# State-space block of a two-layer decoder kernel: skip term, bias product, order of a step, and the order of the first loads

## The chip, the cores and the metric

One core of a Trainium2 chip runs the whole program in one launch. The metric is device time in microseconds (us), from the start to the end of the execution. TensorE (PE), VectorE (DVE), ScalarE (ACT), GpSimd (POOL) and SyncE (SP) each run their own list of instructions. They wait for each other only where the program says so, by semaphores. DMA transfers run beside them.

## The reference

The input `x` is 32 batches of 128 tokens of 128 channels, fp32, with a second input of 77 context tokens for each batch. Six blocks follow each other, each computing `x = x + block(layernorm(x))`: a time-mix block (with a channel mix), an attention over the context, a mixture of 8 experts, a state-space block, a second attention, and a quantised feed-forward block. Two of them matter here: the first, because the program starts with it, and the fourth, which is

```
nx = layernorm(x, ln1_g, ln1_b);  x_proj, gate = split(nx @ in_W + in_b)
mixed = depthwise_conv3(x_proj) + dw_b
dt = softplus(mixed @ dt_W + dt_b);  bt = tanh(mixed @ b_W + b_b);  ct = tanh(mixed @ c_W + c_b)
a = -exp(a_log)
each step of time:  state = exp(dt*a) * state + dt * bt * mixed
                    y = (ct * state + d_skip * mixed) * sigmoid(gate)
x2 = x + y @ out_W + out_b
return x2 + gelu(layernorm(x2, ln2_g, ln2_b) @ f1_W + f1_b) @ f2_W + f2_b
```

## The kernel before, in words

All activations stay in SBUF. Work goes in chunks of 4 batches (512 columns), so there are 8 chunks; a turn `it` of a loop (4 of them, `NIT`) has two chunks, `p` = 0 and 1, each with buffers of its own. Every engine's order is written by hand. The helper `skewed` (L326) runs stages in one step per chunk: a stage given with the number 3 handles in step n the chunk n+3, one given with -1 handles chunk n-1, and within a step the stages run in the order in which they are listed. A step is thus a short list of instructions on each engine, and a stage that comes late in the list waits behind the earlier ones. The blocks of the program are separated by barriers (`nc.Block`): no engine starts the next block before all of them, SP included, have reached the end of this one.

**Loading (`load_block`, L374).** SP issues the two halves of `x` (L386), each with a semaphore of its own. ScalarE's queue issues `pack`, the table of all weights and vectors (L390: 128 rows of 5432 words), then `rows` (L391) and `b_proj` (L392), all on one semaphore, `loaded`. Then comes a barrier (L381), and the time-mix block (L401) starts. In it VectorE takes statistics of `x` (L182), starting with the first half; ScalarE loads a table (L580), waits for `loaded` and prepares weights (L582 to L599); after the statistics come the small instructions of a double normalisation, in turn on VectorE and ScalarE (L187 to L230), and then the first normalised chunks (L236), which TensorE transposes (L288).

**State-space block, first stage (convolution stage).** For each chunk: VectorE normalises (L236), TensorE transposes (L288), ScalarE copies to `hT` with scale and bias (L301), TensorE makes the two input projections (L1728, `inputs`), ScalarE evicts them as `xp` and `sigmoid(gate)` (L1672, L1674), VectorE runs the convolution (L1590, L1592, L1594, `conv`), TensorE makes three products of the result (L1735, `selective`), ScalarE evicts them (L1678, L1681, L1683), and VectorE makes three gate products (L1600, L1602, L1604, `gates`). The order of a step is: on TensorE `inputs` of chunk n+2, `selective` of chunk n, transposes of chunk n+3; on ScalarE the same three; on VectorE normalise n+3, `conv` n+1, `gates` n-1. L1602 leaves `mixed * d_skip * sigmoid(gate)`, the skip term, in `mix`; L1604 leaves `ct * sigmoid(gate)` in `gt`.

**State-space block, second stage (scan stage).** ScalarE computes softplus in three instructions (L1693, L1695, L1697), the decay (L1702), and the normalised residual (L257). VectorE computes dt and u (L1611, L1613), scans over time (L1618), multiplies the state by `gt` into `yT` (L1621), adds TensorE's result to the residual (L1627) and takes statistics (L318); in a step these are chunk n+1 for L1611 and L1613, chunk n for L1618 and L1621, and chunk n-2 for the last two. L1621 waits until TensorE has used the `yT` of two chunks before. TensorE's `out` makes for each of 4 batches three accumulating products of 128 columns: the skip term times `out_W` (L1747), a row of ones times the bias row (L1748), and `yT` times `out_W` (L1749). An fp32 product is two records in the profile, each with its weight load. After the last chunk the second normalisation starts (L187 again).

Of the kernel before, what the change touches and what calls it, by code (L numbers as in the profile page):

```python
# [10 lines left out]
ALU = mybir.AluOpType  # L11
AX = mybir.AxisListType

B, T, C = 32, 128, 128
S = 77
CH = 4
NCH = B // CH
W = CH * T
NIT = NCH // 2
H, HD = 16, 8  # L20
GH = H // 4
E, HID = 8, 512
# [8 lines left out]
           "bq", "bk", "bv", "m_ln1_g", "m_ln1_b", "in_b0", "in_b1", "dw0", "dw1", "dw2", "dw_b", "dt_b",  # L31
           "b_b", "c_b", "a_log", "d_skip", "m_ln2_g", "m_ln2_b", "f1_b0", "f1_b1"]
LAYOUT = ([(n, 1) for n in VECTORS] +
          [("b_fc", E * 4), ("head_mask", GH), ("rank", E), ("ident", 128), ("causal", S),
           ("WkT", C), ("WvT", C), ("WrT", C), ("WoT", C), ("WkeyT", 512), ("WrecT", C), ("WvalT", 4 * C),
           ("qT0", C), ("kT0", C), ("vT0", C), ("oT0", C), ("qT1", C), ("kT1", C), ("vT1", C), ("oT1", C),
           ("router", 32), ("in_W", 2 * C), ("dt_W", C), ("b_W", C), ("c_W", C), ("out_W", C),
           ("f1_W", 2 * C), ("f2_W", 2 * C), ("gate", 3 * C), ("up", 3 * C), ("down", 3 * C)])
AT, NPACK = {}, 0
for _n, _w in LAYOUT:  # L40
    AT[_n] = (NPACK, _w)
    NPACK += _w

ROWS = ["bo0", "m_out_b", "f2_b", "bo1"]

# [27 lines left out]
class Memory:  # L73
# [51 lines left out]
    def bank(self, i):  # L125
        return self.ps[:, i * W:(i + 1) * W]
# [194 lines left out]
def chunk(buf, it, p):  # L321

    return buf[:, bass.ds((it * 2 + p) * CH, CH), :]
# [50 lines left out]
def load_block(nc, mem, ctx, x, pack, rows, b_proj):  # L374


    def sem(n):
        return ctx.enter_context(nc.semaphore(n))

    x_loaded, loaded = [sem("x_loaded0"), sem("x_loaded1")], sem("loaded")  # L380
    with nc.Block() as block:  # L381
        @block.sync
        def _(sp):
            for h in range(2):
                at = slice(h * B // 2, (h + 1) * B // 2)
                sp.dma_start(mem.x[:, at, :], x[at].rearrange("b t c -> t b c")).then_inc(x_loaded[h], 16)  # L386

        @block.scalar
        def _(act):
            act.dma_start(mem.pack[:, :], pack).then_inc(loaded, 16)  # L390
            act.dma_start(mem.rows[:, :], rows).then_inc(loaded, 16)  # L391
            act.dma_start(mem.b_proj[:, :], b_proj).then_inc(loaded, 16)  # L392

        @block.gpsimd
        def _(pool):
            pool.memset(mem.ones[:, :], 1.0)
            pool.memset(mem.hT[:, :, 0:1], 0.0)
    return x_loaded, loaded


def time_mix_block(nc, mem, ctx, x_loaded, loaded):  # L401

    def sem(n):
        return ctx.enter_context(nc.semaphore(n))
# [28 lines left out]
    gated = mem.take(2, W)  # L433
# [31 lines left out]
    with nc.Block() as block:  # L465
        @block.gpsimd
        def _(pool):
            pool.memset(kp[:, :, :, 0:1], NEG).then_inc(init.sem, 1)
            pool.memset(keep[:, :, :, :, 0:1], 0.0).then_inc(init.sem, 1)
            pool.memset(bv[:, :, :, 0:1], 0.0).then_inc(init.sem, 1)  # L470
            pool.memset(wpad[:, :, 0:1], NEG).then_inc(init.sem, 1)
            pool.memset(wneg[:, 3:4], BONUS_CAP).then_inc(init.sem, 1)

        @block.vector
        def _(dve):
# [48 lines left out]

            skewed(dve, NIT, 2, (1, past), (-3, residual), (3, lambda it, p: n1.vector_chunk(dve, it, p)), (0, state), (-1, weighed))
            dve.wait_ge(dx.sem, dx.done(NIT - 1, "stats1"))
            n2.vector_pass(dve)

            def mix(it):
# [47 lines left out]
        def _(act):  # L577
# [51 lines left out]
            def inverses(it, p, final=False):  # L629
# [4 lines left out]

            skewed(act, NIT, 2, (-1, inverses), (1, keeps), (2, keys), (1, values), (3, lambda it, p: n1.scalar_chunk(act, it, p)),
                   (0, lambda it, p: n1.scalar_inner(act, it, p)))
            n2.scalar_seed(act)
            with act.Fori(0, NIT) as it:
                n2.scalar_turn(act, it)
# [20 lines left out]
        def _(pe):  # L660
# [27 lines left out]
                last.then_inc(po.sem, 1)  # L688

            skewed(pe, NIT, 2, (2, keys), (1, values), (3, lambda it, p: n1.tensor_chunk(pe, it, p)), (-2, out))  # L690
            with pe.Fori(0, NIT) as it:
                n2.tensor_turn(pe, it)
            with pe.Fori(0, NIT) as it:
# [820 lines left out]
def state_space_block(nc, mem, ctx):  # L1514

    def sem(n):
        return ctx.enter_context(nc.semaphore(f"ssm_{n}"))
# [30 lines left out]
    sa = Steps(sem("soft_act"), "abs0 exp0 ln0 abs1 exp1 ln1", 1)  # L1548
    sk = Steps(sem("decay_act"), "decay0 decay1", 1)
    sp = Steps(sem("soft_dve"), "dt0 u0 dt1 u1", 1)  # L1550
    sd = Steps(sem("scan_dve"), "state0 y0 state1 y1", 1)
    so = Steps(sem("scan_add"), "add0 stats0 add1 stats1", 1)
    bias_pe, bias_act = sem("bias_pe"), sem("bias_act")
    se = Steps(sem("scan_pe"), "out0 out1", 1)
# [6 lines left out]
    def bt(v):  # L1561
        return v.rearrange("p (b t) -> p b t", b=CH)
# [4 lines left out]
    with nc.Block() as block:  # L1567
# [7 lines left out]
        def _(dve):  # L1575
# [39 lines left out]
            def scan(it, p):  # L1615
                dve.wait_ge(sk.sem, sk.done(it, f"decay{p}"))
                dve.wait_ge(sp.sem, sp.done(it, f"u{p}"))
                dve.tensor_tensor_scan(flat(state[:, p]), flat(decay[:, p]), flat(u[:, p]), 0.0, ALU.mult, ALU.add).then_inc(sd.sem, 1)  # L1618
                dve.wait_ge(sd.sem, sd.done(it, f"state{p}"))
                dve.wait_ge(se.sem, se.done(it - 1, f"out{p}"))  # L1620
                dve.tensor_tensor(bt(yT[:, p]), state[:, p], chunk(gt, it, p), ALU.mult).then_inc(sd.sem, 1)  # L1621

            def residual(it, p, final=False):
                xl = chunk(mem.xl, it, p)
# [34 lines left out]
        def _(act):  # L1659
# [22 lines left out]
                act.wait_ge(ce.sem, ce.done(it, f"c{p}"))  # L1682
                act.activation(ct[:, p], bt(bank(4)), ACT.Tanh, bias=mem.col("c_b")).then_inc(ca.sem, 1)  # L1683

            skewed(act, NIT, 2, (2, inputs), (0, selective), (3, lambda it, p: n4.scalar_chunk(act, it, p)))
            act.wait_ge(ca.sem, ca.done(NIT - 1, "c1"))
            act.wait_ge(a_made, 2)
            act.preload_act_table_set("natural_log_exp_and_others")
# [28 lines left out]
        @block.tensor  # L1717
        def _(pe):
            for s in (n4.pe, n5.pe, ie, ce, se, fh, fe):
                pe.sem_inc(s.sem, s.credit())  # L1720
            pe.matmul(bank(5)[:, 0:C], mem.ones[0:1, :], mem.row("f2_b"), start=True, stop=True).then_inc(bias_pe, 1)

            def inputs(it, p):
                h = chunk(mem.hT, it, p)[:, :, 1:T + 1]
                pe.wait_ge(n4.act.sem, n4.act.done(it, f"ready{p}"))
                for k, name in enumerate("xg"):
                    pe.wait_ge(ia.sem, ia.previous(it, p, name))
                    pe.matmul(bt(bank(k)), mem.mat("in_W", k), h, start=True, stop=True).then_inc(ie.sem, 1)  # L1728

            def selective(it, p):  # L1730
                m = chunk(mix, it, p)
                pe.wait_ge(cd.sem, cd.done(it, f"c{p}"))
                for k, name in enumerate(("dt", "b", "c")):
                    pe.wait_ge(ca.sem, ca.previous(it, p, name))
                    pe.matmul(bt(bank(2 + k)), mem.mat(f"{name}_W"), m, start=True, stop=True).then_inc(ce.sem, 1)  # L1735

            skewed(pe, NIT, 2, (2, inputs), (0, selective), (3, lambda it, p: n4.tensor_chunk(pe, it, p)))
            pe.wait_ge(pd.sem, pd.done(NIT - 1, "cg1"))
            pe.wait_ge(ia.sem, ia.done(NIT - 1, "g1"))

            def out(it, p, final=False):
                pe.wait_ge(so.sem, so.done(it - 1, f"add{p}"))
                skips = chunk(mix, it, p)
                pe.wait_ge(sd.sem, sd.done(it, f"y{p}"))
                for j in range(CH):
                    to = bank(p)[:, j * C:(j + 1) * C]
                    pe.matmul(to, skips[:, j, :], mem.mat("out_W"), start=True, stop=False)  # L1747
                    pe.matmul(to, mem.ones[0:1, :], mem.row("m_out_b"), start=False, stop=False)  # L1748
                    last = pe.matmul(to, yT[:, p, j * T:(j + 1) * T], mem.mat("out_W"), start=False, stop=True)  # L1749
                last.then_inc(se.sem, 1)  # L1750

            for it in range(NIT):
                for p in range(2):
                    out(it, p)
            pe.wait_ge(so.sem, so.done(NIT - 1, "add1"))

            def hidden(it, p):
                h = chunk(mem.hT, it, p)[:, :, 1:T + 1]
                pe.wait_ge(n5.act.sem, n5.act.done(it, f"ready{p}"))
                for k in range(2):  # L1760
                    pe.wait_ge(fa.sem, fa.done(it - 1, f"g{p}{k}"))
                    pe.matmul(bt(bank(2 * p + k)), mem.mat("f1_W", k), h, start=True, stop=True).then_inc(fh.sem, 1)

            def output(it, p):
                pe.wait_ge(fa.sem, fa.done(it, f"g{p}1"))
                pe.wait_ge(fd.sem, fd.done(it - 1, f"add{p}"))
                for j in range(CH):
                    to = bank(4 + p)[:, j * C:(j + 1) * C]
                    for k in range(2):
                        last = pe.matmul(to, act1[:, p, k, j * T:(j + 1) * T], mem.mat("f2_W", k), start=(k == 0), stop=(k == 1))  # L1770
                last.then_inc(fe.sem, 1)

            skewed(pe, NIT, 2, (1, output), (2, hidden), (3, lambda it, p: n5.tensor_chunk(pe, it, p)))
# [307 lines left out]
def build(nc, x, ctx_tokens, pack, rows, b_proj, w_fc, w_proj, v_mask, out):  # L2081
    with ExitStack() as ctx:
        mem = Memory(nc, ctx)
        x_loaded, loaded = load_block(nc, mem, ctx, x, pack, rows, b_proj)
        with mem.block_memory("time_mix", ARENA):
            time_mix_block(nc, mem, ctx, x_loaded, loaded)
        with mem.kept_memory():
            with nc.sbuf_tensor("scores_split0", [128, SCORE_WORDS], F32R) as split, \
                    mem.block_memory("attention0", ARENA - KEPT_WORDS - SCORE_WORDS):
# [72 lines left out]
```

## Time and profile before

| | us |
|---|---|
| median of 3 runs | 1406.21 |
| range of the runs | 1405.8 to 1408.28 |
| the profiled execution | 1405.5 |
| its span, first to last instruction | 1403.7 |
| TensorE busy in it | 1109.9 (79%) |
| VectorE busy | 1011.0 (72%) |
| ScalarE busy | 929.9 (66%) |
| GpSimd busy | 254.0 (18%) |

The mean granted TensorE clock was 0.88 of full speed. A trace gives the start of each instruction and its duration; instructions of an engine overlap a little, so the time that one costs its engine is read from start to start.

### The profile page before, as it was taken

The page shows a single profiled execution, that of the slowest core. Times are in us where ns is not written, and L with a number is a line of the kernel's source. Part 1 is how long each engine was busy: PE and PEld are TensorE (multiplying, and loading weights), DVE is VectorE, ACT ScalarE, POOL GpSimd, SP SyncE. Part 2 cuts the span into 40 slices and gives each one's busy share as a digit, 9 for nine tenths or more (in the row PEclk, how much of TensorE's full clock was granted, in tenths as well). Part 3 has the DMA queues.
Part 4 walks back from the last instruction along what each step waited for, and adds up shares of the span by engine and source line. Part 5 has one row for each costly group of instructions (what it writes and reads, how often), then busy time and mean ns, then how long its engine had stood idle before and what let it go on. Part 6 is the DMA issues. An engine that isn't in the chain of part 4 may idle for free. (4 is left out here: it accounts for less than half of the span.)

```text
span 1403.7 us, 25975 instructions
## 1 busy us (share of the span) xinstructions
PE 1109.9 (79%) x8344; PEld 801.9 (57%) x8344; DVE 1011.0 (72%) x1566; ACT 929.9 (66%) x1481; POOL 254.0 (18%) x333
## 2 busy tenths in 40 slices
PE   1866979699995599999999996869766999668007
PEld 0434767466663488888888883347544767523007
DVE  3998761466666788888888886764677777666894
ACT  2974536477775588888888884672344888636873
POOL 0000002365655200000000000000026666300000
PEclk9985989899997799999999998955788999879558
DMA  4000000111103100000000000000010111000002
GB/s 141 1 0 0 0 24 18 42 33 38 36 2 91 31 1 1 0 0 0 0 0 0 0 0 1 0 1 0 1 42 9 37 36 33 2 0 1 0 0 60
DMA packets 33701, 23.96 MB, mean 17 GB/s; under 512 B 1721, under 2 KB 32473, under 8 KB 33498
## 3 DMA queue, kind: packets, MB, share of 16 engines
q1 hardware_dynamic: 33336, 20.14, 5.2%
q10 hardware_dynamic: 290, 2.85, 0.5%
q8 instruction: 43, 0.70, 0.2%
q14 instruction: 32, 0.26, 0.1%
HBM read 10.80 MB, written 2.10 MB: 9 GB/s over the span
## 5 line engine op out<-in xcount | busy, mean ns | idle before, releaser
L1471 PE MATMUL psum<-experts_split 128*128 128x512 f32 x512 | 203.9, 398 | 2.3 <-DVE experts_split L1375 2.3
L1430 ACT ACTIVATE x_norm<-psum,pack 128x512 f32<-128x512 f32 x256 | 173.9, 690 | 42.8 <-PE psum L1473 42.0
L1472 PE MATMUL psum<-experts_split 128*128 128x512 f32 x512 | 200.5, 392 | 0.0
L1473 PE MATMUL psum<-experts_split 128*128 128x512 f32 x512 | 200.4, 391 | 0.0
L1364 DVE TENSOR_TENSOR x_norm<-x_norm,psum 128x1024 f32<-128x1024 f32 x128 | 155.5, 1220 | 55.9 <-ACT x_norm L1430 48.1
L998 DVE TENSOR_REDUCE attention<-psum 128x16 f32<-128x1232 f32 x64 | 92.3, 1442 | 100.4 <-PE psum L1129 100.3
L1375 DVE TENSOR_TENSOR experts_split<-x_norm,experts_split 128x1024 fp32r<-128x1024 f32 x128 | 154.8, 1222 | 0.3
L1435 ACT ACTIVATE experts_split<-x_norm 128x1024 fp32r<-128x1024 f32 x128 | 135.1, 1062 | 21.2 <-DVE x_norm L1364 20.7
L1078 ACT ACTIVATE attention<-psum 128x512 f32<-128x512 f32 x192 | 110.9, 595 | 35.9 <-PE psum L1136 35.3
L1136 PE MATMUL psum<-pack,attention 128*128 128x128 f32 x768 | 113.3, 284 | 6.7 <-ACT attention L1078 1.6
L1152 PE MATMUL psum<-attention 128*32 128x128 f32 x3072 | 111.9, 279 | 6.3
L1471 PEld LDWEIGHTS psum<-experts_split 128*128 128x128 f32 x512 | 96.7, 189 | 24.9 <-DVE experts_split L1375 3.6
L1059 ACT ACTIVATE attention<-attention 128x1232 f32<-128x1232 f32 x64 | 78.9, 1232 | 45.9 <-DVE attention L1001 45.8
L1472 PEld LDWEIGHTS psum<-experts_split 128*128 128x128 f32 x512 | 96.7, 189 | 21.9 <-issue 1.7
L1473 PEld LDWEIGHTS psum<-experts_split 128*128 128x128 f32 x512 | 96.7, 189 | 20.5
L1136 PEld LDWEIGHTS psum<-pack,attention 128*128 128x128 f32 x768 | 83.6, 142 | 30.5 <-issue 16.3
L1152 PEld LDWEIGHTS psum<-attention 128*32 128x32 f32 x3072 | 74.2, 109 | 37.6 <-ACT attention L1078 23.7
L1001 DVE TENSOR_TENSOR attention<-psum,attention 128x1232 f32<-128x1232 f32 x64 | 92.2, 1441 | 2.9
L932 POOL MEMSET attention<- 128x3072 f32 x2 | 5.3, 2658 | 368.8 <-POOLq L465 191.5
L954 POOL TENSOR_TENSOR attention<-attention 128x384 f32<-128x384 f32 x64 | 65.0, 1015 | 37.0 <-PE psum L1152 36.9
L1877 PE MATMUL psum<-pack,ffn 128*1 128x128 f32 x5 | 1.8, 351 | 87.9 <-DVE ffn L1862 87.9
L1570 POOL MEMSET state_space<- 128x8 f32 x1 | 0.1, 113 | 390.2 <-POOLq L1271 390.2
(290 smaller groups left out, 2174.9 us busy)
## 6 DMA issues: line engine op xcount, KB each, us to landing
pack<-in_pack ACTq DMA_DIRECT2D x1, 2716.0 KB
attention<-attention SPq DMA_DIRECT2D x16, 154.0 KB
attention<-kv SPq DMA_DIRECT2D x16, 154.0 KB
out<-x_res SPq DMA_DIRECT2D x8, 256.0 KB, 2.3
x_norm<-in_w_fc SPq DMA_DIRECT2D x12, 128.0 KB, 2.3
x_norm<-in_w_proj SPq DMA_DIRECT2D x12, 128.0 KB, 2.2
attention<-in_ctx_tokens SPq DMA_DIRECT2D x8, 154.0 KB
attention<-attention SPq DMA_DIRECT2D x8, 104.0 KB
```

The lines of the kernel that those rows point to most:

```text
L998: dve.tensor_reduce(by_group(mx[:, n % 2].unsqueeze(2))[:, :, :, 0], scores, AX.X, ALU.max).then_inc(d.sem, 1)
L1001: dve.tensor_tensor(by_group(shifted[:, n % 2]), scores, by_group(mx[:, n % 2].unsqueeze(2).broadcast_to([128, H, S])), ALU.subtract).then ...
L1078: act.activation(pT[:, k], bank(4 + (NK * n + k) % 2), ACT.Copy).then_inc(af.sem, 1)
L1136: last = pe.transpose(bank(4 + (NK * n + k) % 2)[:, grp * T:(grp + 1) * T], prob[:, n % 2, grp * GS + 128 * k:grp * GS + 128 * k + 128], m ...
L1152: last = pe.matmul(bank(6 + n % 2)[rows, at:at + T], lhs[:, k, rows], pT[:, k, grp * T:(grp + 1) * T], start=(k == 0), stop=(k == NK - 1))
L1364: dve.tensor_tensor(g, g, bank(4 + e % 2).unsqueeze(1).broadcast_to([128, 2, W]), ALU.mult).then_inc(dw.sem, 1)
L1375: dve.tensor_tensor(hid_lo[:, e % 2, 2 * h:2 * h + 2], g, f(hid_hi[:, e % 2, 2 * h:2 * h + 2]), ALU.subtract).then_inc(dw.sem, 1)
L1430: act.activation(hid[:, e % 2, k], bank(k), ACT.Gelu_apprx_tanh, bias=mem.col("b_fc", e * 4 + k)).then_inc(ag.sem, 1)
L1435: act.activation(hid_hi[:, e % 2, 2 * h:2 * h + 2], hid[:, e % 2, 2 * h:2 * h + 2], ACT.Copy).then_inc(ah.sem, 1)
L1471: pe.matmul(out, w_hi, x_lo, start=start, stop=False)
L1472: pe.matmul(out, w_lo, x_hi, start=False, stop=False)
L1473: return pe.matmul(out, w_hi, x_hi, start=False, stop=stop)
```

## The change

Three edits.

1. Loading: in `pack` the vectors, the expert bias, the identity and the first four weight matrices come first (703 columns); ScalarE's queue loads only these, and SP's queue loads the other columns as a third transfer behind the two halves of `x`, on a semaphore of its own, `rest_loaded`. All engines of the time-mix block wait for it: GpSimd after its memsets, the others before the second normalisation.
2. Convolution stage: on TensorE and ScalarE `selective` stands ahead of `inputs` in the step.
3. Scan stage: the scanned state is multiplied by `gt` in place, and a further VectorE instruction adds the skip term to it and writes `yT`. TensorE's skip products are gone, and the bias is one product of 512 columns for the chunk. Its chunks run in a loop instead of unrolled.

```diff
-          [("b_fc", E * 4), ("head_mask", GH), ("rank", E), ("ident", 128), ("causal", S),
-           ("WkT", C), ("WvT", C), ("WrT", C), ("WoT", C), ("WkeyT", 512), ("WrecT", C), ("WvalT", 4 * C),
+          [("b_fc", E * 4), ("ident", 128), ("WkT", C), ("WvT", C), ("WrT", C), ("WoT", C),
+           ("head_mask", GH), ("rank", E), ("causal", S), ("WkeyT", 512), ("WrecT", C), ("WvalT", 4 * C),
...
+FIRST_PACK = AT["head_mask"][0]
...
                 sp.dma_start(mem.x[:, at, :], x[at].rearrange("b t c -> t b c")).then_inc(x_loaded[h], 16)
+            sp.dma_start(mem.pack[:, FIRST_PACK:], pack[:, FIRST_PACK:]).then_inc(rest_loaded, 16)
...
-            act.dma_start(mem.pack[:, :], pack).then_inc(loaded, 16)
+            act.dma_start(mem.pack[:, 0:FIRST_PACK], pack[:, 0:FIRST_PACK]).then_inc(loaded, 16)
...
+            pool.wait_ge(rest_loaded, 16)
...
             dve.wait_ge(dx.sem, dx.done(NIT - 1, "stats1"))
+            dve.wait_ge(rest_loaded, 16)
             n2.vector_pass(dve)
...
+            act.wait_ge(rest_loaded, 16)
             n2.scalar_seed(act)
...
+            pe.wait_ge(rest_loaded, 16)
             with pe.Fori(0, NIT) as it:
                 n2.tensor_turn(pe, it)
...
-    sd = Steps(sem("scan_dve"), "state0 y0 state1 y1", 1)
+    sd = Steps(sem("scan_dve"), "state0 gated0 y0 state1 gated1 y1", 1)
...
                 dve.wait_ge(sd.sem, sd.done(it, f"state{p}"))
+                dve.tensor_tensor(state[:, p], state[:, p], chunk(gt, it, p), ALU.mult).then_inc(sd.sem, 1)
+                dve.wait_ge(sd.sem, sd.done(it, f"gated{p}"))
                 dve.wait_ge(se.sem, se.done(it - 1, f"out{p}"))
-                dve.tensor_tensor(bt(yT[:, p]), state[:, p], chunk(gt, it, p), ALU.mult).then_inc(sd.sem, 1)
+                dve.tensor_tensor(bt(yT[:, p]), state[:, p], chunk(mix, it, p), ALU.add).then_inc(sd.sem, 1)
...
-            skewed(act, NIT, 2, (2, inputs), (0, selective), (3, lambda it, p: n4.scalar_chunk(act, it, p)))
+            skewed(act, NIT, 2, (0, selective), (2, inputs), (3, lambda it, p: n4.scalar_chunk(act, it, p)))
...
-            skewed(pe, NIT, 2, (2, inputs), (0, selective), (3, lambda it, p: n4.tensor_chunk(pe, it, p)))
+            skewed(pe, NIT, 2, (0, selective), (2, inputs), (3, lambda it, p: n4.tensor_chunk(pe, it, p)))
...
                 pe.wait_ge(so.sem, so.done(it - 1, f"add{p}"))
-                skips = chunk(mix, it, p)
                 pe.wait_ge(sd.sem, sd.done(it, f"y{p}"))
+                pe.matmul(bank(p), mem.ones[0:1, :], biases, start=True, stop=False)
                 for j in range(CH):
-                    to = bank(p)[:, j * C:(j + 1) * C]
-                    pe.matmul(to, skips[:, j, :], mem.mat("out_W"), start=True, stop=False)
-                    pe.matmul(to, mem.ones[0:1, :], mem.row("m_out_b"), start=False, stop=False)
-                    last = pe.matmul(to, yT[:, p, j * T:(j + 1) * T], mem.mat("out_W"), start=False, stop=True)
+                    last = pe.matmul(bank(p)[:, j * C:(j + 1) * C], yT[:, p, j * T:(j + 1) * T], mem.mat("out_W"),
+                                     start=False, stop=(j == CH - 1))
                 last.then_inc(se.sem, 1)
 
-            for it in range(NIT):
-                for p in range(2):
-                    out(it, p)
+            biases = mem.row("m_out_b").unsqueeze(1).broadcast_to([1, CH, C])
+            skewed(pe, NIT, 2, (0, out))
```

## Rows read from the trace of the kernel before

**Rows 1.** Timeline of VectorE, start: start, duration, line, operation, [idle before <- releaser].
```profile
14.39 6.49 DVE L182 BATCH_NORM_STATS2 bn<-x_res 128x6 f32<-128x128 f32 x32 [14.39 <-DMA x_res<-in_x]
```

**Rows 2.** Lines L386, L390 and L381 in the trace: duration ns min/median/max, start.
```profile
L386 SPq DMA_DIRECT2D x_res<-in_x x2: 931/3838/6745, 0.8 to 2.2; - x2
L390 ACTq DMA_DIRECT2D pack<-in_pack x1: 391/391/391, 0.8 to 0.8; - x1
L381 POOLq EVENT_SEMAPHORE  x2: 17/17/17, 9.4 to 9.5; - x2
```

**Rows 3.** DMA queues, us 4 to 6 (two rows), then 12 to 13 (one): packets, MB, share.
```profile
q10 hardware_dynamic: 40, 0.87, 100.9%
q1 hardware_dynamic: 11, 0.02, 2.9%
...
q1 hardware_dynamic: 154, 0.29, 105.4%
```

**Rows 4.** Timeline of ScalarE, first 17 us.
```profile
12.35 0.20 ACT L582 ACTIVATE time_mix<-pack 128x1 f32<-128x1 f32 x1 [0.91 <-DMA b_proj<-in_b_proj]
15.80 0.98 ACT L599 ACTIVATE time_mix<-pack,time_mix 128x128 f32<-128x128 f32 x3
```

**Rows 5.** Timeline of TensorE, convolution stage.
```profile
865.66 3.78 PE L1728 MATMUL psum<-hT,pack 128*128 128x512 f32 x4 [0.93 <-ACT hT L301]
869.24 0.69 PE L288 MATMUL psum<-pack,state_space 128*128 128x128 f32 x4
880.76 1.98 PE L1728 MATMUL psum<-hT,pack 128*128 x4 [1.23 <-ACT hT L301]
882.58 2.74 PE L1735 MATMUL psum<-state_space,pack 128*128 x6
885.15 0.60 PE L288 MATMUL psum<-pack,state_space 128*128 128x128 f32 x4
886.97 1.98 PE L1728 MATMUL psum<-hT,pack 128*128 x4 [1.22 <-ACT hT L301]
```

**Rows 6.** Timeline of ScalarE, convolution stage.
```profile
885.35 0.69 ACT L1683 ACTIVATE state_space<-psum,pack 128x512 f32<-128x512 f32 x1
885.94 0.77 ACT L301 ACTIVATE hT<-psum,pack 128x512 f32 x1
```

**Rows 7.** Timeline of VectorE, both stages.
```profile
879.85 0.69 DVE L1600 TENSOR_TENSOR state_space<-state_space 128x512 f32<-128x512 f32 x1 [1.23 <-ACT state_space L1683]
880.58 0.75 DVE L1602 SCALAR_TENSOR_TENSOR state_space<-state_space,pack 128x512 f32<-128x512 f32 x1
886.07 0.69 DVE L1600 TENSOR_TENSOR state_space<-state_space 128x512 f32<-128x512 f32 x1 [0.96 <-ACT state_space L1683]
919.01 0.69 DVE L1611 SCALAR_TENSOR_TENSOR state_space<-state_space 128x512 f32<-128x512 f32 x1 [1.14 <-ACT state_space L1697]
987.83 0.21 DVE L187 TENSOR_TENSOR bn_sums<-bn 128x32 f32<-128x32 f32 x1 [0.16 <-DVE bn L318]
```

**Rows 8.** Groups of us 860 to 1062: count, busy us, mean ns, idle before and releaser.
```profile
L1600 DVE TENSOR_TENSOR state_space<-state_space 128x512 f32<-128x512 f32 x8 | 5.5, 693 | 7.5 <-ACT state_space L1683 7.5
L1621 DVE TENSOR_TENSOR state_space<-state_space 128x512 f32<-128x512 f32 x8 | 5.5, 692 | 14.0 <-PE psum L1749 14.0
L1627 DVE TENSOR_TENSOR x_norm<-x_norm,psum 128x512 f32<-128x512 f32 x4 | 2.7, 684 | 11.1 <-PE psum L1749 11.1
```

**Rows 9.** Stretches: length, busy us of PE, PEld, DVE, ACT, POOL, then PEclk.
```profile
880.00:898.50 18.50, 14.98 (x42) 6.96 (x42) 15.21 (x30) 12.17 (x19) 0.00 (x0) 1.00 0.00 0
926.00:985.00 59.00, 59.00 (x190) 44.87 (x190) 31.50 (x61) 25.01 (x53) 0.00 (x0) 0.50 0.00 1
```

**Rows 10.** Timeline of TensorE, one batch of the scan stage.
```profile
935.25 0.63 PE L1747 MATMUL psum<-pack,state_space 128*128 128x128 f32 x2
935.81 0.79 PE L1748 MATMUL psum<-rows,ones 1*128 1x128 f32 x2
936.53 0.80 PE L1749 MATMUL psum<-pack,state_space 128*128 128x128 f32 x2
```

More of the change, by code:

```diff
@@ L378, in sem @@
         return ctx.enter_context(nc.semaphore(n))
-    x_loaded, loaded = [sem("x_loaded0"), sem("x_loaded1")], sem("loaded")
+    x_loaded, loaded, rest_loaded = [sem("x_loaded0"), sem("x_loaded1")], sem("loaded"), sem("rest_loaded")
     with nc.Block() as block:
@@ L397, in _, with time_mix_block @@
             pool.memset(mem.hT[:, :, 0:1], 0.0)
-    return x_loaded, loaded
-def time_mix_block(nc, mem, ctx, x_loaded, loaded):
+    return x_loaded, loaded, rest_loaded
+def time_mix_block(nc, mem, ctx, x_loaded, loaded, rest_loaded):
     def sem(n):
@@ L2083, in build @@
         mem = Memory(nc, ctx)
-        x_loaded, loaded = load_block(nc, mem, ctx, x, pack, rows, b_proj)
+        x_loaded, loaded, rest_loaded = load_block(nc, mem, ctx, x, pack, rows, b_proj)
         with mem.block_memory("time_mix", ARENA):
-            time_mix_block(nc, mem, ctx, x_loaded, loaded)
+            time_mix_block(nc, mem, ctx, x_loaded, loaded, rest_loaded)
         with mem.kept_memory():
```

## The prediction

> **What bounds the kernel now.** I began with the page's busy shares: no engine is full over the span, TensorE is nearest with 79%, so the limit changes from stage to stage. Then I went to the stages that the change touches, in four views: the timeline of the first 26 us, the timelines of the convolution stage, the groups of the state-space block with their releasers, and the busy time by stretch.
>
> *Start.* VectorE's first statistics begin at 14.39 us, released by the first half of `x`, and run without a gap for 6.49 us, to 20.88; the chain behind them is serial [rows 1]. SP issues the second half at 2.2 us and is held 6.7 us by it, until 8.9; the barrier opens at 9.5 [rows 2]. In us 4 to 6 the queue of `pack` moved 0.87 MB in 40 packets and the queue of `x` 0.02 MB in 11; alone, the latter moves 0.29 MB in a microsecond [rows 3]. So `x` (2.1 MB) is not slow by itself, it stands behind `pack`. ScalarE's preparation ends at 16.8 and is covered by the statistics [rows 4].
>
> *Convolution stage.* A step takes 6.21 us on TensorE (880.76 to 886.97) and 6.22 on VectorE (879.85 to 886.07); VectorE waits 0.96 of it for `ct`, the last eviction of `selective`, and TensorE 1.22 for `hT` [rows 5, 7]. This is a loop: TensorE runs `inputs` for 1.82 us, then `selective` for 2.57 (880.76, 882.58, 885.15), ScalarE evicts `ct` (started 885.35), then copies `hT` (885.94, for 0.77), and only then does TensorE's next `inputs` start, at 886.97 [rows 5, 6]. The sum is the step. VectorE's own work is 6.22 - 0.96 = 5.26.
>
> *Scan stage.* TensorE is busy in 59.00 of 59.00 us, at clock 0.50, that is at 1.2 GHz, with 190 records: 0.31 us each, 7.45 for the 24 of a chunk [rows 9]. VectorE waits for it at two places, 14.0 + 11.1 = 25.1 us in all [rows 8]. The stage runs from 919.01 to 987.83, 68.8 us [rows 7].
>
> **Start, part by part.** ScalarE's queue now carries 703 of 5432 columns (0.36 MB) and 0.07 MB of small tables; the other 2.42 MB come behind `x` on its own queue. Alone at 0.29 MB/us [rows 3], `x` takes 7.2 us; with first data at about 2 us (estimate: issue at 0.8 and a microsecond more), 0.43 MB beside it (about 1 us) and, allowed, a microsecond from the last byte to the semaphore, the first half lands at some 7.5 and the second at some 11.3. Now the barrier: SP has a third issue, priced 0.39 by the like one of `pack` [rows 2]. If the 6.7 us hold of the second issue stays, the barrier opens at 9.9, and VectorE starts at 10.3: gain 4.1. If the hold was the starved queue, it shortens, the barrier is at 5 to 7, VectorE starts at 7.5 to 8, pauses for the second half until 11.3 and ends the statistics at 14.5: gain 6.4. The hold is nearest to the starving (SP waits while 0.02 MB in 2 us go through), but not surely all of it: I take 5.5. ScalarE's preparation moves with the barrier; from 11.44 (12.35 less its wait of 0.91) it takes 4.4 us, to 15.9 [rows 4], before VectorE needs it at best at 14.5 + 1.0 = 15.5; with an early barrier it is earlier still, and with a late one the statistics end at 16.8. Cover holds. The waits on `rest_loaded`: 2.42 MB behind `x` land by about 20 us even at 0.29 MB/us, and VectorE, ScalarE and TensorE reach their wait only after the time mixing's first stage; GpSimd has nothing behind its own. Cost nothing.
>
> The Trainium skill, "DMA: Bandwidth & Descriptors", section "Queues, rings and completion order", says that each DMA engine takes turns between its queues packet by packet, whatever a packet's size. By that rule a row of `pack` in its packets of 22 KB took ten times the bytes of an `x` packet of 2 KB, and with the new 2.8 KB rows the turns are nearly even while they last. The trace agrees (40 packets against 11, with forty times the bytes). By it the gain would be the upper value, 6.4.
>
> **Convolution stage.** Nothing is added or removed; two stages change place on TensorE and ScalarE. TensorE's `selective` of chunk n now needs only `conv` of n, done a step earlier, so it runs while ScalarE copies `hT`, and the loop above is cut. What is late next: VectorE with 5.26 us a step, against TensorE with 1.82 + 2.57 + 0.60 = 4.99 and ScalarE with 5 x 0.69 + 0.77 = 4.2. The VectorE waits for `ct` are 7.5 us in all [rows 8], and 1.14 more stand ahead of 919.01 for ScalarE's softplus of the first chunk, which follows the last `ct` [rows 7]: together 8.6. Against that, `inputs` of chunk 2 now stands behind `selective` of chunk 0, so the third `conv` comes about a microsecond later; but the first `gates` is ready when it ends, where today it waits 1.23. Walking the chunks with these durations puts the eight `gates` 5.26 apart three times, then 4.2 twice, then 2.1 twice, where today they are 6.22 and 6.0 and 2.6 apart. The first softplus result then comes 8.4 us earlier. Bounds: 0 (another loop of the same length) and 8.6. I take 8.2.
>
> **Scan stage.** On TensorE a chunk has now 2 records of 512 columns and 8 of 128. At 1.2 GHz four records of 512 take 869.24 - 865.66 = 3.58 us [rows 5], so two take 1.8; 8 x 0.31 = 2.5; together 4.3 instead of 7.45. At 2.4 GHz half of that. A one-row product of 128 columns costs 0.72 a pair now [rows 10]; if the bias product kept that price per column it would take 2.9, and the chunk 5.4. VectorE gets one instruction more, 0.73 from start to start, as L1600 to L1602 [rows 7]: 8 x 0.73 = 5.8 us. Its own time in the stage is 68.8 - 25.1 = 43.7, of which I keep all small waits; with the addition 49.5. That is about 6 us a chunk in the full steps, above TensorE's 4.3 or 5.4, so the 25.1 us of waits go and VectorE sets the pace; ScalarE needs 25.01 us in 59.00 for most of the stage [rows 9]. What comes back is the last chunk: TensorE's last product (about 0.7 after `yT`, since it waits for a residual addition, then 4.3) against 3.1 us of VectorE's remaining work: 1.9 us wait, none at 2.4 GHz. 49.5 + 1.9 = 51.4, less some 0.8 of today's wait for ScalarE's third softplus, which the longer steps swallow: 50.6. Gain 68.8 - 50.6 = 18.2. Bounds 14 (TensorE at 5.4 with VectorE behind it in some steps) and 20.
>
> **Sum.** 5.5 + 8.2 + 18.2 = 31.9. The profiled execution took 1405.5 for a span of 1403.7, so 1373.6 on its own scale; the median of the runs is 0.7 above it: 1374.3, forecast 1374. The stages behind are unchanged, but their start moves against TensorE's clock, for which I allow 3 us either way.
>
> **Rivals.**
> *A. The wait in the convolution stage moves and does not go* (for instance to `conv`, because `xp` now comes after `selective`): the 8.2 are missing, 1382 us. For it: TensorE's 4.99 us and VectorE's 5.26 are close, and the first steps start late; against: every result has a step or more of slack in the walk.
> *B. The third issue holds SP until `x` has drained*, to about 11.5: the barrier opens at 12, VectorE starts at 12.4, gain 2.0 instead of 5.5: 1378. For it: the second issue is held 6.7 us today [rows 2]; against: `pack`, whose rows are like the third transfer's, went out in 0.39.
> *C. Slower: the convolution stage runs at 1.2 GHz.* Its place is TensorE's step, whose price would be 10.0 instead of 4.99: 3.58 for `inputs`, 5.4 for `selective`, 1.0 for transposes, 4.7 above VectorE's 5.26. Work of 8 x 5.4 + 6 x 3.6 + 5 x 1.0 = 70 us from 873 on ends at 943, 27.5 later than today's last `selective`; less 5.5 + 18.2 that is +4: 1410. It decides from about 7 of the 8 steps on (31.9 / 4.7). For it: the scan stage lies at 0.50 though TensorE never pauses there; against: this stage stands at 1.00 today with TensorE busy in 15.0 of 18.5 us [rows 9], and the new order makes it busier.
> The Trainium skill, "TensorE: Matmul & The Clock Gate", section "HAM oscillation — how this bites in real kernels", warns that pauses between groups of products bring the clock down. The scan stage gets such pauses, but it is at the low clock already, and the sum above is made at that clock.
> *D. The scan stage stays bound by TensorE* at nearly its old pace, because the products cost by instruction and wait rather than by column: gain there about 5, 1387.
>
> **Chances.** Forecast 0.60, A 0.15, B 0.17, C 0.03, D 0.04, all else 0.01. A measurement of this kernel tells 0.2% (2.8 us) from no change. Slower by more: C and the rest, 0.03; within: 0.01; faster 0.96. Range: the gains at their best, 6.4 + 8.6 + 20 with 2 of clock luck, give 1369; I go to 1367. Upward A and B together give 1386; I take 1385, which leaves D and C out.
>
> **What would show it.** Start: L182 in two runs of 16, the first from about 8 us, L187 near 15.4 (right), or L182 at 10.3 or 12.4 without a gap (hold remains). Convolution: L1600 after `ct` without wait, steps of 5.3 us, L1611 8 us nearer to the stage's start. Scan: no VectorE wait for TensorE but the last, steps near 6 us, L1611 to L187 50.6 us, clock still 0.50. The prediction fails if the scan stage saves under 12 us, or if stages that the change doesn't touch move by more than 5.

## The result, and the profile after

The changed kernel takes 1372.68 us (median of 4 runs, 1372.34 to 1374.74) against 1406.01 for the kernel before on the same chip: ratio 0.9763, 95% interval 0.9746 to 0.978, that is 33.3 us or 2.4% less. The forecast was 1374 with a range of 1367 to 1385. The profiled execution took 1372.72 us for a span of 1370.9; its line numbers are 1 to 8 above those of before (L182 is L183, L1611 is L1617, L1600 is L1606, L1627 is L1635; in the later experiments they differ again, the operations are the same).

The start, in the timelines of the changed kernel: SP and ScalarE's queue, then VectorE and ScalarE.

```profile
0.81 3.35 SPq L387 DMA_DIRECT2D x_res<-in_x  x2
4.21 3.61 SPq L388 DMA_DIRECT2D pack<-in_pack  x1
8.23 0.11 POOL L470 MEMSET time_mix<- 128x8 f32 x1 [7.18 <-POOLq L382]
9.01 6.28 DVE L183 BATCH_NORM_STATS2 bn<-x_res 128x6 f32<-128x128 f32 x32 [9.01 <-PEq L382]
13.55 0.98 ACT L603 ACTIVATE time_mix<-pack,time_mix 128x128 f32<-128x128 f32 x3
15.33 0.22 DVE L188 TENSOR_TENSOR bn_sums<-bn 128x32 f32<-128x32 f32 x1
```

The releaser of the first statistics is no longer the transfer of `x` [rows 1] but the barrier. They start at 9.01 instead of 14.39, and the chain behind is 5.6 us earlier (L188 at 15.33, before at 20.92). It is still 5.6 us earlier at the first instruction of the state-space block: 858.02 before, 852.44 now.

The convolution stage, timelines of TensorE and then VectorE:

```profile
876.60 0.60 PE L289 MATMUL psum<-pack,state_space 128*128 128x128 f32 x4
...
881.33 0.60 PE L289 MATMUL psum<-pack,state_space 128*128 128x128 f32 x4
...
879.14 0.68 DVE L1606 TENSOR_TENSOR state_space<-state_space 128x512 f32<-128x512 f32 x1
884.30 0.69 DVE L1606 TENSOR_TENSOR state_space<-state_space 128x512 f32<-128x512 f32 x1
```

Neither engine waits any more: a step is 5.16 us on VectorE (879.14 to 884.30) where it was 6.22 [rows 7]; the waits of 0.96 and 1.22 of [rows 5, 7] are gone. TensorE needs 4.73 (876.60 to 881.33). The last four steps are shorter, as walked: the eight `gates` come 5.17 us apart three times, then 4.15 twice and 2.1 twice.

The scan stage, from its first instruction on VectorE to the normalisation behind it, with the last wait; then TensorE's two rows of one chunk, and the whole stretch (busy us of PE, PEld, DVE, ACT, POOL, then the clock):

```profile
904.94 0.69 DVE L1617 SCALAR_TENSOR_TENSOR state_space<-state_space 128x512 f32<-128x512 f32 x1 [0.75 <-ACT state_space L1705]
954.28 0.69 DVE L1635 TENSOR_TENSOR x_norm<-x_norm,psum 128x512 f32<-128x512 f32 x1 [1.84 <-PE psum L1754]
956.04 0.21 DVE L188 TENSOR_TENSOR bn_sums<-bn 128x32 f32<-128x32 f32 x1 [0.16 <-DVE bn L319]
...
934.21 2.06 PE L1752 MATMUL psum<-rows,ones 1*128 1x512 f32 x2 [2.68 <-DVE x_norm L1635]
936.21 2.08 PE L1754 MATMUL psum<-pack,state_space 128*128 128x128 f32 x8
...
904.90:956.00 51.10, 32.51 (x80) 18.22 (x80) 43.19 (x80) 30.30 (x61) 0.00 (x0) 0.50 0.00 1
```

The stage lasts 51.10 us instead of 68.82 [rows 7]. VectorE's waits for TensorE, 25.1 us in [rows 8], have shrunk to the last one of 1.84. TensorE needs about 4.1 us a chunk and now waits for VectorE. The clock is still 0.50.

By stage: start 5.6, convolution stage 8.5 (60.99 to 52.50), scan stage 17.7, together 31.8; another 1.0 came in the unchanged stages behind it, for a span 32.8 us shorter.

### The profile page after: what moved, and what is told of

Same layout as the page of the kernel before. It is cut to its first block and busy times, and to the rows that moved or that the text cites. A ratio compares the mean times of both kernels' runs of the same rounds, so it can differ in the third digit from the quotient of the medians.

```text
span 1370.9 us, 25793 instructions
## 1 busy us (share of the span) xinstructions
PE 1080.0 (79%) x8232; PEld 773.5 (56%) x8232; DVE 1015.0 (74%) x1574; ACT 930.6 (68%) x1481; POOL 254.1 (19%) x333
## 5 line engine op out<-in xcount | busy, mean ns | idle before, releaser
L1441 ACT ACTIVATE experts_split<-x_norm 128x1024 fp32r<-128x1024 f32 x128 | 135.1, 1062 | 21.3 <-DVE x_norm L1370 20.8
```

Of the source, the lines that this page charges most:

```text
L1441: act.activation(hid_hi[:, e % 2, 2 * h:2 * h + 2], hid[:, e % 2, 2 * h:2 * h + 2], ACT.Copy).then_inc(ah.sem, 1)
```

## The experiments

Each is one profile beside a run of the kernel before; where times of several runs are given, it was timed in rounds. The stage times are read as above.

**1. The first edit alone (e1_load, and timed as e12_load_timed).** The diff is the loading part of the change, nothing else.

> The kernel before with the first edit alone (703 columns of the table on ScalarE's queue, the rest as a third transfer behind x). If the three gains add without touching each other: statistics from 9.0 us instead of 14.4, everything after it 5.6 us earlier, span 1403.7 - 5.6 = 1398.1. If part of the 5.6 us came from or is lost to the other edits: the span is off this by 2 us or more.

Measured: the statistics' sums at 15.15 us (5.8 earlier), but the state-space block at 854.83, 3.2 earlier, and a span of 1400.8, off the expected 1398.1. So part of the gain was missing, outside of the code that was changed. The repetition:

> The first edit alone again, now timed against the kernel before. In its first profile 5.8 us were gained at the start, 4.4 were left at the end of the time mixing and 3.2 at the start of the state-space block, while the changed kernel had kept all 5.6. Theory, that the difference is where TensorE's clock rises and falls in the stages between, which differs from run to run: the times scatter over 2 to 3 us and their median is 4 to 6 us under that of the kernel before. Rival, that the first edit alone really loses half of its gain later: all times 2 to 3.5 us under.

Measured: 1401.38 us median, six times from 1399.70 to 1402.68, against 1406.39 before: ratio 0.9964 (0.9951 to 0.9976), 5.0 us. The gain is real and nearly whole in the median, with a scatter of 3 us. In the eight other profiles with this edit in some form, the changed kernel's among them, the state-space block begins between 851.96 and 854.68, while the start differs by at most 0.8 us. Kernels without the edit scatter as much: in experiments 2, 3 and 8, which leave the loading as it was, the block begins at 857.28, 857.70 and 860.47, against 858.02 before. That the clock makes this scatter is shown only for the convolution stage (next experiment); for the stages between it is an inference.

**2. The second edit alone (e2_order).**

```diff
-skewed(pe, NIT, 2, (2, inputs), (0, selective), ...)
+skewed(pe, NIT, 2, (0, selective), (2, inputs), ...)     # and the same on ScalarE
```

> The kernel before with the second edit alone (selective ahead of inputs on TensorE and ScalarE). Loop theory: the waits of VectorE for the last eviction go, the first softplus step starts 8.5 us earlier (910.5 instead of 919.0), span 1403.7 - 8.5 = 1395.2. Rival, that this gain needed the shorter start or another phase of TensorE's clock: less than 5 us.

Measured: span 1395.0. The stage lasted 54.5 us (857.28 to 911.79), 6.5 less than before and 2.0 more than in the changed kernel. The stretches of e2_order and then of the changed kernel tell why; the columns are as above:

```profile
857.30:870.00 12.70, 6.51 (x14) 3.27 (x14) 8.49 (x36) 5.01 (x11) 0.00 (x0) 0.50 0.00 1
870.00:874.00 4.00, 3.57 (x5) 1.42 (x6) 1.61 (x6) 1.06 (x2) 0.00 (x0) 0.51 0.00 0
874.00:912.00 38.00, 33.69 (x97) 15.87 (x95) 33.87 (x61) 32.27 (x47) 0.00 (x0) 0.99 0.00 0
```

```profile
852.40:863.00 10.60, 4.49 (x10) 2.37 (x11) 6.43 (x33) 3.92 (x9) 0.00 (x0) 0.55 0.00 1
863.00:866.00 3.00, 2.01 (x8) 0.91 (x7) 2.93 (x7) 1.36 (x2) 0.00 (x0) 0.87 0.00 0
866.00:905.00 39.00, 34.84 (x100) 16.26 (x98) 34.47 (x63) 32.99 (x48) 0.00 (x0) 1.00 0.00 0
```

TensorE goes from 1.2 to 2.4 GHz 16 us into the stage in the one and 11 us into it in the other; before that its products cost double. The next experiment has the old order and the late rise too: its convolution stage took 63.1 us against 60.99 before. Late rise against late rise the edit is worth 8.6 us, early against early 8.5; the late rise came again in two later profiles (62.9 us in the old order in e12_load_timed, 54.5 in the new one in experiment 11). The loop theory stands, and 2 us either way belong to the clock.

**3. The third edit alone (e3_scan).** The diff is the scan part of the change.

> The kernel before with the third edit alone (skip term on VectorE, bias as one product). TensorE theory: the scan stage lasts 51.1 us instead of 68.8, span 1403.7 - 17.7 = 1386.0, clock still 0.50 there. Rival, that the stage's gain depends on when it starts against the clock: off by 2 us or more, or another clock in the stage.

Measured: span 1385.1; scan stage 51.1 us (920.76 to 971.86), clock 0.50, as in the changed kernel. The stage's gain does not depend on the other two edits.

**4. Same bytes, small rows (e4_pieces).**

```diff
-            act.dma_start(mem.pack[:, :], pack).then_inc(loaded, 16)
+            for at in range(0, NPACK, 512):
+                to = min(at + 512, NPACK)
+                act.dma_start(mem.pack[:, at:to], pack[:, at:to]).then_inc(loaded, 16)
```

The waits on `loaded` count the additional pieces.

> The kernel before, same bytes on the same two queues, but the table is loaded in 11 pieces of up to 512 columns, so that a row of a piece is 2 KB, the size of the packets of x, where it was 21.7 KB. Packet theory (the engines take turns between the queues packet by packet, so large packets starve x): both move side by side, the first half of x lands at 8 to 10 us instead of 14.4, the second near 14, and SP's second issue is held much less than 6.7 us; statistics end at 17 to 18 instead of 20.9. Bytes theory (the engines are simply full with 4.9 MB, first come first served): first half at 14.4, as before.

Measured: VectorE's timeline; then the DMA queues in us 6 to 8, first in the kernel before and then here (packets, MB, share; q1 is the queue of `x`, q10 that of `pack`):

```profile
9.22 3.19 DVE L182 BATCH_NORM_STATS2 bn<-x_res 128x6 f32<-128x128 f32 x16 [9.22 <-DMA x_res<-in_x]
14.99 3.19 DVE L182 BATCH_NORM_STATS2 bn<-x_res 128x6 f32<-128x128 f32 x16 [2.57 <-DMA x_res<-in_x]
...
q10 hardware_dynamic: 37, 0.80, 93.3%
q1 hardware_dynamic: 34, 0.07, 8.9%
...
q1 hardware_dynamic: 176, 0.36, 55.9%
q10 hardware_dynamic: 176, 0.33, 48.4%
```

The first half of `x` is there at 9.2 instead of 14.4, with not a byte less to load; in two microseconds the queue of `x` moves 0.36 MB where it had moved 0.07. These microseconds are chosen because the pieces of `pack` are issued by then (ScalarE's queue issues them from 0.75 to 6.15): in us 4 to 6 part of the effect is only that `pack` goes out later. SP's second issue takes 2.16 us instead of 6.75. It was the large rows of `pack` that kept `x` waiting. As a kernel it gains little, as the table itself now lands last: ScalarE's first use of it moves from 12.35 to 17.02, and the first normalised chunk from 25.26 to 24.63. The Trainium skill ("DMA: Bandwidth & Descriptors", "Queues, rings and completion order") has each DMA engine take turns between its queues packet by packet. Both traces agree: 37 packets against 34 before and 176 against 176 here, nearly even turns with very uneven bytes before. The 40 against 11 that the prediction took for it [rows 3] are not even turns, since `x` had no packet yet in the first of those two microseconds.

**5. The bias again as four products (e5_bias4).**

```diff
-                pe.matmul(bank(p), mem.ones[0:1, :], biases, start=True, stop=False)
                 for j in range(CH):
+                    pe.matmul(to, mem.ones[0:1, :], mem.row("m_out_b"), start=True, stop=False)
```

> The changed kernel with the bias again as four products of 128 columns (skip term stays on VectorE). Theory, that VectorE sets the pace and only the count of TensorE's records above its slack matters: 16 records x 0.31 = 5.0 us a chunk, under VectorE's 6.2, so the steps keep 6.2 us and only the last chunk adds about 1 us: scan stage 52 us instead of 51.1. Rival, that the merged bias product carries a good part of the 17.7 us: 56 us or more.

Measured: scan stage 55.5 us, 4.4 more than merged: 3.5 above my theory and just short of the rival's 56. TensorE's timeline says what my 5.0 us a chunk missed:

```profile
940.60 0.79 PE L1754 MATMUL psum<-rows,ones 1*128 1x128 f32 x2
941.32 0.80 PE L1755 MATMUL psum<-pack,state_space 128*128 128x128 f32 x2
942.05 0.79 PE L1754 MATMUL psum<-rows,ones 1*128 1x128 f32 x2
```

A pair of records costs 0.72 us beside a one-row product, 0.36 a record, not the 0.31 that I had averaged over a chunk of three kinds. 16 records are 5.8 us, TensorE never catches up, and VectorE waits for it at the last two chunks, for 1.96 and 4.19 us.

**6. The skip term back on TensorE, the bias merged (e6_skip_pe).**

```diff
-                dve.tensor_tensor(bt(yT[:, p]), state[:, p], chunk(mix, it, p), ALU.add).then_inc(sd.sem, 1)
+                dve.tensor_tensor(bt(yT[:, p]), state[:, p], chunk(gt, it, p), ALU.mult).then_inc(sd.sem, 1)
...
                 pe.matmul(bank(p), mem.ones[0:1, :], biases, start=True, stop=False)
+                    pe.matmul(to, skips[:, j, :], mem.mat("out_W"), start=False, stop=False)
```

> The changed kernel with the skip products back on TensorE and VectorE's addition gone (bias stays one product). Theory: TensorE sets the pace again, 2.0 us for the bias and 16 records of 0.25 to 0.31 us, 6.0 to 7.0 us a chunk, VectorE needs 5.5: scan stage 57 to 65 us, with VectorE waiting for TensorE in every step. Rival, that the skip products were not what held the stage: 52 us or less.

Measured: scan stage 50.6 us (905.02 to 955.63), span 1371.1: as good as the changed kernel, and my theory fell. TensorE's timeline of one chunk at the low clock, and three stretches of the stage:

```profile
923.17 2.07 PE L1751 MATMUL psum<-rows,ones 1*128 1x512 f32 x2
925.17 0.80 PE L1754 MATMUL psum<-pack,state_space 128*128 128x128 f32 x2
925.76 0.63 PE L1755 MATMUL psum<-pack,state_space 128*128 128x128 f32 x2
926.18 0.63 PE L1754 MATMUL psum<-pack,state_space 128*128 128x128 f32 x2
...
928.88 1.12 PE L1751 MATMUL psum<-rows,ones 1*128 1x512 f32 x2
...
905.00:925.00 20.00, 13.23 (x38) 8.46 (x38) 15.46 (x23) 16.77 (x32) 0.00 (x0) 0.50 0.00 1
925.00:940.00 15.00, 12.76 (x65) 9.71 (x65) 12.94 (x27) 10.59 (x23) 0.00 (x0) 0.84 0.00 1
940.00:955.60 15.60, 13.06 (x44) 9.24 (x42) 9.53 (x24) 2.93 (x8) 0.00 (x0) 0.50 0.00 1
```

Between products of the same kind a pair costs 0.43 us (925.76 to 926.18), so a chunk is 5.7 us even at 1.2 GHz (923.17 to 928.88), close to VectorE's pace without the addition; and from 928.9 on the clock is high for some 10 us. Either half of the edit takes about 1.7 us off TensorE's chunk: 7.45 before [rows 9], 5.8 without the skip products (experiment 5), 5.7 with the bias merged. What tells them apart is that the skip products can only go at the price of an instruction on VectorE, while merging the bias costs nothing. The remaining waits are again the last two, 1.61 and 4.12 us, at the low clock. This is one profile, and what the stage takes without the 10 us of high clock is not shown.

**7. The third transfer behind the barrier, the bias product ahead of the wait (e7_late_hoist).**

```diff
+        @block.sync                       # in the time-mix block, no longer in load_block
+        def _(sp):
+            sp.dma_start(mem.pack[:, FIRST_PACK:], pack[:, FIRST_PACK:]).then_inc(rest_loaded, 16)
...
+                pe.matmul(bank(p), mem.ones[0:1, :], biases, start=True, stop=False)
                 pe.wait_ge(sd.sem, sd.done(it, f"y{p}"))
```

> The changed kernel with two moves. The third transfer is issued behind the barrier, by SP's program of the time-mix block: if its 3.6 us hold is what delays the barrier, the barrier opens near 4.7, the statistics start when the first half of x lands, 8.0, pause until 11.6 and end at 14.8 instead of 15.3. And the bias product is issued ahead of TensorE's wait for yT: VectorE's last wait of 1.84 us goes, scan stage 49.3 instead of 51.1. If the hold is bound to the queue and not to the barrier, or the last wait has another cause, neither moves.

Measured: the statistics start at 7.91 and 11.47, each released by its half of `x`, and the sums are at 14.70, 0.6 us earlier than in the changed kernel. The transfer is held 3.0 us also there, where nobody waits for SP. The scan stage stays at 51.05: the bias product must wait for the addition that frees its bank, and that stands behind `yT` on VectorE, so moving it ahead of the wait for `yT` bought nothing: VectorE's last wait is still 1.77 us. The span was 1372.2, 1.3 more than the changed kernel's in spite of the earlier start; the state-space block began at 853.70 instead of 852.44, within the scatter of experiment 1.

**8. One-row products against 128-row products (e8_deep).** The kernel before, with this line changed, so that its output is not the block's:

```diff
-                    pe.matmul(to, mem.ones[0:1, :], mem.row("m_out_b"), start=False, stop=False)
+                    pe.matmul(to, mem.ones[:, :], mem.mat("out_W"), start=False, stop=False)
```

> The kernel before, where the one-row bias products are replaced by products of 128 rows (ones times out_W, so the output's bias term is not the reference's), same count and columns. If it is the one-row products that keep the clock of the scan stage at 0.50 with TensorE never idle: the clock rises to 1.00 in the stage, TensorE's chunk falls from 7.5 to about 3.7 us, VectorE becomes the bound and the stage lasts about 45 us. If they have nothing to do with it: clock 0.50 and 68.8 us.

Measured: the scan stage took 45.4 us (921.44 to 966.85) instead of 68.8, with the same 192 records on TensorE; nothing else of the change is in it. The stretch, and TensorE's records while the clock was low in it:

```profile
921.40:966.90 45.50, 28.87 (x192) 27.46 (x192) 37.87 (x73) 30.30 (x61) 0.00 (x0) 0.79 0.00 1
...
944.14 0.63 PE L1747 MATMUL psum<-pack,state_space 128*128 128x128 f32 x2
944.57 0.64 PE L1748 MATMUL psum<-pack,ones 128*128 128x128 f32 x2
```

The mean clock is 0.79 where it was 0.50 for 59 us without a pause [rows 9], and TensorE is busy for 28.9 us only. That the clock never rose in this stage came from the shape of the bias product. The 23.4 us, however, have two causes that this run does not part, since the price of a record at the low clock fell too: a pair takes 0.43 us (944.14 to 944.57), so a chunk of 12 pairs takes 5.1 us at 1.2 GHz where it took 7.45 [rows 9]. That alone brings TensorE below VectorE's own pace of 5.5 us (43.7 us over eight chunks), so that some 8 x 2.35 = 19 us would have come without any rise of the clock (estimate). The clock matters most at the end, where VectorE has nothing else to do. Its last two waits are 1.61 and 4.12 us in experiment 6, at the low clock, and 0.40 and 1.05 in experiment 10, where the clock is at 0.77 in the mean of these two chunks. That is 4.3 us, the whole difference between the two stages, and up to 0.9 us of it is the price of the records again (5.7 us a chunk against 5.3 at the low clock).

**9. and 10. Versions meant to beat both (e9_deep4, e10_deep1).** The changed kernel with the third transfer behind the barrier, the skip products on TensorE, and the bias in row 0 of a zeroed tile.

```diff
+            pool.memset(bias_rows, 0.0).then_inc(padded, 1)
+            pool.wait_ge(padded, 4)
+            pool.tensor_copy(bias_rows[0:1, :], mem.row("m_out_b")).then_inc(padded, 1)
...
+                    pe.matmul(to, mem.ones[:, :], bias_rows, start=False, stop=False)   # e9: four of 128 columns
+                pe.matmul(bank(p), mem.ones[:, :], biases, start=True, stop=False)      # e10: one of 512 columns
```

> A version meant to be faster than both: the changed kernel with the third transfer behind the barrier, and in the scan stage the old form (skip products on TensorE, no addition on VectorE, four bias products) but with the bias in row 0 of a zeroed 128-row tile, so that each bias product has 128 rows and the same result. Clock theory (one-row products hold the low clock): clock 0.8 or more in the stage, VectorE sets the pace without its addition, stage 45.5 us instead of 51.1, whole kernel 5.6 + 0.6 under the changed one: near 1366 to 1367 us. If the stage's clock rose in the last test for another reason (the data of the products): 68 us, about 1390.

> The same version, but with the bias as one 128-row product of 512 columns a chunk. Clock theory: as the four products, stage 45.5 us while the clock holds; TensorE has less to do (about 2.8 us a chunk of 5.6 at 2.4 GHz), so the clock may fall for a while, and then TensorE needs 6 to 7 us a chunk: 45.5 to 51 us, whole kernel 1366 to 1372.

Measured: e9 1368.84 us median of 4 (1365.57 to 1369.04), ratio to the kernel before 0.9725 (0.9709 to 0.9741); e10 1369.33 (1366.31 to 1370.49), ratio 0.9738 (0.9722 to 0.9755); before 1406.56. In both the scan stage takes 46.3 us. In e9 the stretch reads

```profile
904.40:950.80 46.40, 27.75 (x192) 26.64 (x192) 37.97 (x73) 30.28 (x61) 0.00 (x0) 0.82 0.00 1
```

so VectorE sets the pace, with 37.97 of 46.4 us. The stage is 0.8 us over the 45.5 expected, and e9 as a whole 2 us over its 1366 to 1367. The medians are 3.8 and 3.4 us below that of the changed kernel, which was timed on another occasion. By the times of the touched stages it should be 4.8 for the scan and 0.3 to 0.7 for the start; in e9's profile 1.4 us are lost again in stages that none of these edits touches, in e10's nothing is. Which of the two is better can't be told. They are the fastest versions found. The changed kernel's own form (the addition on VectorE) with a 128-row bias product was not run, so why its clock stays at 0.50, with TensorE busy for 32.5 of 51.1 us, is open.

**11. The addition on GpSimd (e11_pool_add).** `yT` is written by `pool.tensor_tensor(..., ALU.add)`, TensorE waits for that.

> The changed kernel (third transfer behind the barrier) with the addition of the skip term on GpSimd, idle in this stage, instead of VectorE; TensorE waits for GpSimd. If VectorE's 8 x 0.73 us are what the stage pays for the addition: VectorE's steps fall from 6.2 to 5.5 us, GpSimd needs about 1.4 us for 512 columns, the tail grows by 0.7: scan stage 46 us, clock 0.50. If the two engines disturb each other or GpSimd takes over 3 us: 50 us or more.

Measured: scan stage 48.1 us (906.61 to 954.69), span 1369.0, one run, 2 us over the expected 46. GpSimd's rows take 1.35 us each. VectorE's steps fall to between 5.0 and 5.8 us, but beside GpSimd's first two additions its product for u took 1.64 and 1.52 us instead of 0.69, and these additions took 1.63 and 1.53 instead of 1.26, so the two engines did disturb each other there. The tail is longer too: the last two residuals wait 0.85 and 2.42 us for TensorE at the low clock. The convolution stage had the late rise of the clock (54.5 us), which the span includes. Better than the addition on VectorE, not as good as none.

## Why the prediction was right, and where it was not

- *Start, 5.5 forecast, 5.6 measured.* `x` landed at 8.0 and 11.6, where 7.5 and 11.3 were forecast, and it was starved by `pack`, as the argument had it (experiment 4). The step that missed is the price of the third issue, "0.39 by the like one of `pack`": it took 3.61 us. The hold of the second issue went with its cause (1.97 us instead of 6.7), but the third got a hold of its own, so the barrier opened at 8.2, between the two cases from which I had taken a middle value. That 5.5 met 5.6 is luck in part: neither of the two cases happened. Taken behind the barrier, the start is 0.6 us better (experiment 7).
- *Convolution stage, 8.2 forecast, 8.5 measured*, with steps of 5.2 us (5.26), the third `conv` later and the first `gates` without a wait, as walked. TensorE's step was put at 4.99 and took 4.73, as the transposes were counted with their duration of 0.60 and not from start to start. What the sum did not have is the moment at which the clock rises in the stage, worth 2 us (experiment 2); in the changed kernel it rose as early as before.
- *Scan stage, 18.2 forecast, 17.7 measured*, with a last wait of 1.84 (1.9) and TensorE at 4.1 us a chunk (4.3). Right as a sum; incomplete as an explanation. I took the clock of 0.50 as a given of the stage, and the price of a record as the mean of its kinds. Experiments 5, 6 and 8 show that the one-row bias products stood behind both, behind the price of 0.31 a record (0.21 without them) and the clock that never rose: with them merged, the skip products could have stayed on TensorE for the same time, and with them 128 rows deep, 5 us less is possible. VectorE's addition, half of what the edit does, bought nothing (51.1 us with it, 50.6 without). TensorE's 4.1 against 4.3 a chunk hides two misses that partly cancel: the one-row bias product took 2.0 us, not 1.8, the eight short records 2.1, not 2.5.
- *Rivals.* A: the wait went. B: SP was held, but 3.6 us and not until `x` had drained. C: the stage's steps ran at 1.00. D: the products did cost by kind as well as by column, but the dear kind, the short one-row products between the others, was removed by the edit itself.
- *Sum.* 31.9 forecast, 31.8 in the three stages, 1.0 more behind them, inside the 3 us that I had allowed for the clock.

## What to carry to other kernels

Before moving work off a full TensorE, read its clock and the prices of its records by kind: a stage that is busy without a pause at 1.2 GHz may be held by its one-row products, and deepening or merging them can do more than removing real work. A load that is needed first is helped by keeping transfers with large rows off the other queue until it has gone; and the last issue ahead of a barrier is paid by every engine. When two engines hand a buffer to each other inside one step, list the stage first that needs nothing from this step.

## What the runs showed of the hardware

- TensorE stayed at 1.2 GHz for 59 us in which it was busy in 59.00 us, while a third of its products had one row; with as many products, all of 128 rows, it was at 2.4 GHz for more than half of the stage (mean 0.79, experiment 8). The Trainium skill, "TensorE: Matmul & The Clock Gate", section "What's actually happening", has the clock set by how busy the engine has been recently; by that alone the busy stage should have come up. A busy row in the profile is not enough for it; here the measurement decides.
- At 1.2 GHz a 128-column fp32 record cost 0.21 us among 128-row records (experiments 6 and 8), and 0.36 where one-row and 128-row products took turns (experiment 5).
- The queue of 2 KB packets moved 0.07 MB in 2 us beside 21.7 KB rows and 0.36 MB beside 2 KB rows, with nearly as many packets as the other queue both times (experiment 4).
- An issue of a 2.4 MB transfer behind 2.1 MB of which nearly all was still queued held SP for 3.6 us; the issue of 2.8 MB in the same kind of rows into ScalarE's empty queue took 0.39 [rows 2].
